# Embedding by units of time, places of their own for the first units, loads and head tiles, and a new order of all work

## The edit

The embedding's six banks hold three units of time by two halves now, and the 36 matmuls are issued as three runs of twelve, each with its own place; a run takes twelve steps of every sequence. The first tile's second matmul waits for the two activations of its unit. The places of the first two units (`PRE0_AT`, `PRE1_AT`), of the loads of the first scan unit (`LOAD0_AT`) and of each tile of the head (`HEAD_FROM`) have tables of their own, and all other places are new numbers. One wait is added: the first `conv1` of a unit waits for the `crep` of the unit before. The arithmetic is the same.

```diff
@@ -67,37 +67,52 @@
 DBANKS = 2
 CRING = 4
 
-E_SEQS = [(0, 11), (11, 22), (22, 32)]
...
-SCAN_AT = {"read": (-1.73, -1.23, -0.43, -0.1, 2.75, 3.64, 4.75, 5.31),
-           "step": (-1.12, -0.65, -0.14, 1.46, 3.05, 4.55, 4.95, 5.72), "aload": (-1.61, -1.06, 1.27, 2.78),
-           "uload": (-1.28, -0.97, 1.18, 4.78)}
-
-
...
-PRE_AT = {"hist": (-15.59,), "inx": (-12.92, -12.09, -11.59, -11.38), "conv0": (-12.3, -11.87, -11.17, -10.57),
-          "csilu0": (-11.38, -11.31, -10.38, -9.75), "conv1": (-10.06, -10.01, -9.77, -9.74),
-          "csilu1": (-9.39, -8.99, -8.98, -8.96), "ing": (-10.44, -10.05, -9.87, -9.03), "gone": (-4.08,),
-          "projn": (-7.36,), "crep": (-6.13,), "brep": (-5.52,), "zed": (-7.07,), "cb": (-6.64,), "lu": (-5.32,),
-          "sabs": (-6.73,), "sexp": (-6.52,), "sln": (-6.37,), "dt": (-5.34,), "proda": (-4.76,),
-          "storea": (-2.55, -2.42, -2.98, -3.01), "xnat": (-5.32, -4.38, -4.24), "prodb": (-4.24,), "iadd": (-2.77,),
-          "storeb": (-1.75, -1.89, -1.5, -1.3), "storei": (-0.83, -0.98, -0.79, -0.55), "w_in": (-5.71,), "w_x": (-5.12,),
-          "rows": (0.18,)}
-FIRST = 2.69
-
-HEAD_AT = {"hxt": -6.96, "hop1": -4.02, "hop2": -1.21, "hrstd0": -1.7, "hquant": 2.1, "hqt": 7.63, "hffn": 11.33,
-           "hrstd1": 15.44, "hout": 16.21}
-HEAD_GAP = 3.06
-EMB_AT = {"rowst": -4.07, "hid": -7.11, "erstd": -5.8, "enorm": -3.89, "xrstd": -1.34, "xnorm": 2.23, "xturn": 3.64}
+E_STEPS = SEQ // UNITS
+
+
+
+
+SCAN_AT = {"read": (-2.05, -1.63, -1.0, -0.13, 2.43, 2.51, 3.41, 5.04),
+           "step": (-2.04, -1.35, -0.56, -0.03, 2.44, 2.82, 4.65, 5.52), "aload": (-3.43, -2.14, 1.2, 2.17),
+           "uload": (-3.51, -2.36, 0.66, 2.25)}
+
+
...
+PRE_AT = {"hist": (-12.25,), "inx": (-11.13, -11.1, -10.81, -10.66), "conv0": (-11.12, -11.05, -10.59, -10.47),
+          "csilu0": (-10.76, -10.48, -9.67, -9.54), "conv1": (-10.4, -9.59, -9.23, -9.11),
+          "csilu1": (-9.49, -9.19, -8.72, -8.11), "ing": (-10.08, -8.29, -7.48, -4.67), "gone": (-3.5,), "projn": (-7.08,),
+          "crep": (-2.63,), "brep": (-6.5,), "zed": (-6.38,), "cb": (-3.32,), "lu": (-5.93,), "sabs": (-6.08,),
+          "sexp": (-6.02,), "sln": (-5.38,), "dt": (-5.3,), "proda": (-4.73,), "storea": (-3.81, -4.25, -3.89, -3.89),
+          "xnat": (-4.04, -3.8, -3.62), "prodb": (-3.55,), "iadd": (-2.9,), "storeb": (-3.65, -3.57, -1.79, -1.15),
+          "storei": (-1.86, -1.89, -1.73, -2.03), "w_in": (-5.58,), "w_x": (0.57,), "rows": (0.57,)}
+
+PRE0_AT = {"hist": (-54.22,), "inx": (-39.44, -38.74, -38.07, -36.8), "conv0": (-39.36, -38.65, -37.01, -36.31),
+           "csilu0": (-35.06, -34.19, -33.48, -33.29), "conv1": (-30.34, -28.58, -28.16, -26.27),
+           "csilu1": (-25.68, -25.35, -24.43, -21.95), "ing": (-26.92, -26.87, -24.73, -21.92), "gone": (-21.82,),
+           "projn": (-21.15,), "crep": (-7.04,), "brep": (-19.53,), "zed": (-19.77,), "cb": (-13.02,), "lu": (-18.18,),
+           "sabs": (-19.58,), "sexp": (-17.9,), "sln": (-16.9,), "dt": (-16.53,), "proda": (-15.19,),
+           "storea": (-24.2, -24.85, -6.24, -30.26), "xnat": (-15.65, -15.62, -14.97), "prodb": (-8.68,), "iadd": (-5.45,),
+           "storeb": (-23.02, -19.76, -15.94, -21.82), "storei": (-18.43, -2.75, -17.41, -13.42)}
+PRE1_AT = {"hist": (-25.72,), "inx": (-24.65, -22.42, -21.98, -20.22), "conv0": (-21.04, -20.49, -17.79, -14.95),
+           "csilu0": (-16.08, -15.12, -14.78, -14.53), "conv1": (-14.58, -14.45, -13.91, -13.62),
+           "csilu1": (-11.92, -11.76, -11.53, -10.94), "ing": (-29.18, -28.99, -27.78, -16.21), "gone": (-2.63,),
+           "projn": (-8.55,), "crep": (-2.21,), "brep": (-4.21,), "zed": (-8.48,), "cb": (-8.29,), "lu": (-3.54,),
+           "sabs": (-8.21,), "sexp": (-8.12,), "sln": (-4.93,), "dt": (-7.06,), "proda": (-4.39,),
+           "storea": (-5.03, -4.21, -7.24, -5.67), "xnat": (-6.39, -6.04, -5.67), "prodb": (-4.13,), "iadd": (-3.27,),
+           "storeb": (-4.8, -3.11, -2.66, -3.99), "storei": (-2.75, -3.42, -2.87, -2.73)}
+LOAD0_AT = {"aload": (-5.42, -5.03, -1.57, -1.52), "uload": (-21.2, -5.33, -1.73, -1.46)}
+
+HEAD_AT = {"hxt": 1.75, "hop1": 4.48, "hop2": 7.7, "hrstd0": 10.9, "hquant": 11.61, "hqt": 17.06, "hffn": 21.62,
+           "hrstd1": 24.92, "hout": 25.21}
+HEAD_FROM = {"tile": (-10.44, -6.57, -5.74, -1.9, -0.58, 5.33, 8.76, 14.15, 15.85)}
+EMB_AT = {"emb": -33.33, "hidden": -31.54, "rowst": -15.49, "hid": -29.2, "erstd": -29.18, "enorm": -25.41, "xrstd": -25.03,
+          "xnorm": -16.86, "xturn": -15.43}
 EMB_TILE = 2.63
-EMB_FROM = {0: -26.04, 3: -13.99, 6: -7.86}
+EMB_FROM = {0: -29.58, 3: -13.77, 6: -2.41}
 
 
 def chunks_of(c):
@@ -114,19 +129,19 @@
 
     def embed(k, tiles):
         t = EMB_FROM[tiles[0]]
+        for j in range(KP):
+            at(t + EMB_AT["emb"] + 0.15 * j if k else -60, "emb", k, j)
+        for m in range(KH):
+            at(t + EMB_AT["hidden"] + 0.1 * m if k else -59, "hidden", k, m)
         if k == 0:
-            for j in range(KP):
-                at(-60, "emb", j)
-            for j in range(2 * len(E_SEQS)):
-                at(-59, "hidden", j)
             at(t + EMB_AT["rowst"], "rowst")
         for n, c in enumerate(tiles):
             for kind in ("hid", "erstd", "enorm", "xrstd", "xnorm", "xturn"):
                 at(t + EMB_TILE * n + EMB_AT[kind], kind, *((0, c) if kind[0] == "x" else (c,)))
 
     def pre(l, i):
-        t = 8 * unit(l, i) - (0 if l or i else FIRST)
-        for kind, times in PRE_AT.items():
+        t = 8 * unit(l, i)
+        for kind, times in (PRE_AT if t > 8 else PRE1_AT if t else PRE0_AT).items():
             for m, after in enumerate(times):
                 if kind in ("w_in", "w_x", "rows"):
                     if i == UNITS - 1 and l + 1 < LAYERS:
@@ -146,8 +161,9 @@
             if c < CH:
                 at(t + SCAN_AT["step"][2 * k + gp], "step", l, c, gp)
         if c < CH:
-            at(t + SCAN_AT["aload"][k], "aload", l, c)
-            at(t + SCAN_AT["uload"][k], "uload", l, c)
+            loads = SCAN_AT if t else LOAD0_AT
+            at(t + loads["aload"][k], "aload", l, c)
+            at(t + loads["uload"][k], "uload", l, c)
 
     def post(l, c):
         first, last = (2 * (CH * l + x) + 2 for x in chunks_of(c))
@@ -165,7 +181,7 @@
                 at(last + times[c % UTILES], kind, l, c)
 
     def head(c):
-        t = 8 * LAYERS * UNITS + HEAD_GAP * c
+        t = 8 * LAYERS * UNITS + HEAD_FROM["tile"][c]
         for kind, after in HEAD_AT.items():
             if kind[:-1] == "hrstd":
                 at(t + after, kind[:-1], c, int(kind[-1]))
@@ -567,7 +583,7 @@
                     sp.dma_start(out.rearrange("h (s t) c -> t (h s) c", t=SEQ)[TS * c:TS * c + TS], x_tok[:, c, :]).then_inc(stored, 16)
 
             def first_weights():
-                sp.wait_ge(emb_full, 2 * len(E_SEQS))
+                sp.wait_ge(emb_full, KH * UNITS)
                 for l in range(2):
                     sp.dma_start(wout_sb[:, l], w_out[l]).then_inc(wout_in, 16)
 
@@ -697,14 +713,15 @@
             def item_act(item):
                 kind = item[0]
                 if kind == "hidden":
-                    k, m = divmod(item[1], KH)
-                    a, e = E_SEQS[k]
-                    act.wait_ge(emb_full, item[1] + 1)
-                    if item[1] == 0:
+                    _, i, m = item
+                    n = KH * i + m
+                    act.wait_ge(emb_full, n + 1)
+                    if n == 0:
                         act.wait_ge(emb_in, 5 * 16)
-                    nc.scalar.activation(h1T[:, m].rearrange("p (t q) -> p q t", q=SEQS)[:, a:e],
-                                         emb_ps[item[1]][:, 0:(e - a) * SEQ].rearrange("p (q t) -> p q t", t=SEQ), ACT.Silu,
-                                         bias=b1_sb[:, m:m + 1]).then_inc(emb_done, 1)
+                    nc.scalar.activation(
+                        h1T[:, m, UT * i:UT * i + UT].rearrange("p (t q) -> p q t", q=SEQS),
+                        emb_ps[n][:, 0:UT].rearrange("p (q t) -> p q t", t=E_STEPS), ACT.Silu,
+                        bias=b1_sb[:, m:m + 1]).then_inc(emb_done, 1)
                 elif kind == "rowst":
                     b = taken(act, item)
                     nc.scalar.activation(rows_t[0:LAYERS * ROW_COLS, :], dense_ps[0:LAYERS * ROW_COLS, b, 0:P],
@@ -754,6 +771,7 @@
                         act.wait_ge(conv_done, n_conv(l, i, 0, c) + 1)
                         if c == 0 and unit(l, i):
                             taken(act, ("xnat", *divmod(unit(l, i) - 1, UNITS), 2))
+                            taken(act, ("crep", *divmod(unit(l, i) - 1, UNITS)))
                     w = C_CW + (KD * v + c) * TAPS
                     nc.scalar.activation(conv_out(v, c), by_time(pads[:, v, c, HIST:]), ACT.Identity,
                                          scale=par_sb[:, l % 2, w + TAPS - 1:w + TAPS],
@@ -857,12 +875,12 @@
             def item_pe(item):
```

(21 more changed lines are left out.)

## The program it belongs to

```python
h = tok(x)                        # patches (32 x 36 tokens, 768) @ W1 + b1, silu, @ W2 + b2 -> 256
h = layernorm(h + mamba(h))       # below
h = layernorm(h + ffn(h))         # fp8 (e4m3) inputs, x @ weight.T + bias

def mamba(h):                     # H = 256, DI = 512, N = 16, A = -(1..16)
    x = ln(h, in_norm)
    for l in range(4):
        xi, res = split(ln(x) @ in_proj[l].T)
        xi = silu(xi)
        for c in range(2):
            xi = silu(causal_dwconv4(xi, conv[l, c]))
        dt_raw, B, C = split(xi @ x_proj[l].T)          # 1, 16, 16 columns
        dt = softplus(dt_raw * dt_proj_w[l] + dt_proj_b[l])
        for t in range(36):                             # state (32, 512, 16)
            s = s + dt[t] * (s * A + xi[t] * B[t])
            y[t] = s @ C[t]
        y = ln(y + xi * D[l]) * sigmoid(res)
        x = x + y @ out_proj[l].T
    return gelu(x @ op1.T + op1_b) @ op2.T + op2_b + h
```

## Where the time went without the edit

| | before |
|---|---|
| median of the runs | 857.87 us (855.0 to 862.21) |
| profiled execution | 860.68 us, span 858.9 us |
| PE busy | 737.6 us (86%) |
| DVE busy | 709.2 us (83%) |
| ACT busy | 536.8 us (62%) |
| POOL busy | 569.1 us (66%) |
| DMA in the first slice (21.5 us) | 289 GB/s |
| last chunk of the scan read out, in the chain of waits | 784.5 us |

### Profiler output for the unedited kernel

One profiled execution on the slowest core, in us unless ns is written; L12 is line 12 of the kernel. 1 busy time (PEld: TensorE's weight loads), 2 busy tenths in 40 slices (PEclk: granted clock), 3 DMA queues, 4 the chain that ended last, 5 costly groups with the idle time before them and its releaser, 6 DMA issues.

```text
span 858.9 us, 13009 instructions
## 1 busy us (share of the span) xinstructions
PE 737.6 (86%) x3887; PEld 338.4 (39%) x3887; DVE 709.2 (83%) x1158; ACT 536.8 (62%) x985; POOL 569.1 (66%) x732
## 2 busy tenths in 40 slices
PE   7676768999998999989999999899899898898782
PEld 4444413334334344353343343433533434223361
DVE  5477718989989889889799898898897988987687
ACT  0374585867868877777677778677777876113231
POOL 0274883885987968868869778599688785312233
PEclk9985769999999999999999999999999999899996
DMA  8100593883965847848739468668395594686011
GB/s 289 56 26 13 121 222 95 198 222 82 222 178 130 210 107 176 216 122 207 210 82 216 114 163 217 169 145 228 94 211 142 118 234 119 139 225 148 7 38 56
DMA packets 59785, 128.06 MB, mean 149 GB/s; under 512 B 9812, under 2 KB 15236, under 8 KB 59204
## 3 DMA queue, kind: packets, MB, share of 16 engines
q1 hardware_dynamic: 59716, 127.23, 58.8%
HBM read 74.48 MB, written 52.72 MB: 148 GB/s over the span
## 4 chain that ended last, share of the span: by engine, by line
PE 27%; POOL 26%; DVE 21%; ACT 10%; issue 8%; SPq 5%; DMA 2%; POOLq 0%; DVEq 0%; ACTq 0%
POOL pads L633 13%; POOL xi L633 4%; POOL late L648 4%; DVE late L1331 4%; PE dense_ps L911 3%; PE readout L949 3%; PE decay L963 3%; PE dense_ps L1007 3%; ACT prods L766 2%; SPq L519 2%; PE sums L988 2%; PE dense_ps L901 2%; DVE xs L1242 2%; PE dense_ps L927 2%; ACT pads L758 1%
## 5 line engine op out<-in xcount | busy, mean ns | idle before, releaser
L766 ACT ACTIVATE prods<-pads,par_sb 128x384 f32<-128x384 f32 x276 | 156.6, 608 | 25.0 <-POOL xi L633 16.6
L901 PE MATMUL dense_ps<-xT,win_sb 128*128 128x384 f32 x384 | 151.2, 521 | 20.2 <-ACT gate_sb L739 10.5
L633 POOL TENSOR_TENSOR pads<-pads,prods 128x384 f32<-128x384 f32 x138 | 149.4, 1083 | 28.6 <-ACT prods L766 15.5
L633 POOL TENSOR_TENSOR xi<-xi,prods 128x384 f32<-128x384 f32 x138 | 138.1, 1011 | 13.9 <-ACT prods L766 0.5
L1335 DVE TENSOR_TENSOR late<-inject,late 128x1024 f32<-128x1024 f32 x88 | 107.8, 1225 | 9.2
L974 PE MATMUL inject<-late,lu 28*64 28x512 f32 x768 | 111.0, 649 | 1.6 <-DVE late L1335 0.5
L1331 DVE SCALAR_TENSOR_TENSOR late<-decay,late 128x1024 f32<-128x1024 f32 x88 | 106.8, 1214 | 5.0 <-PE decay L963 4.6
L901 PEld LDWEIGHTS dense_ps<-xT,win_sb 128*128 128x128 f32 x384 | 67.7, 194 | 102.7 <-DVE xs L1289 23.7
L949 PE MATMUL readout<-late,lq 128*48 128x512 f32 x384 | 106.5, 630 | 0.8 <-DVE late L1321 0.7
L963 PE MATMUL decay<-late,cst_sb 24*64 24x512 f32 x704 | 100.2, 640 | 7.0 <-DVE late L1331 4.9
L648 POOL TENSOR_TENSOR late<-gate_sb,late 128x512 f32<-128x512 f32 x36 | 63.9, 1774 | 57.7 <-ACT late L814 57.6
(11 more groups left out here) (165 smaller groups left out, 1370.2 us busy)
## 6 DMA issues: line engine op xcount, KB each, us to landing
xd<-xs SPq DMA_DIRECT2D x48, 448.0 KB, 6.6
late<-xd SPq DMA_DIRECT2D x96, 224.0 KB
xd<-xs SPq DMA_DIRECT2D x48, 384.0 KB, 6.1
late<-xd SPq DMA_DIRECT2D x88, 192.0 KB
yd<-xs SPq DMA_DIRECT2D x48, 192.0 KB, 4.8
late<-yd SPq DMA_DIRECT2D x72, 128.0 KB, 4.2
late<-xd SPq DMA_DIRECT2D x88, 96.0 KB
win_sb<-w_in SPq DMA_DIRECT2D x4, 1024.0 KB, 7.2
```

What stands on the lines that cost most here:

```text
L633: nc.gpsimd.tensor_tensor(acc, acc, by_time(prods[:, m % CRING, :]), ALU.add).then_inc(added, 1)
L766: nc.scalar.activation(prods[:, m % CRING, :], pads[:, v, c, SEQS * k:SEQS * k + UT], ACT.Copy, scale=par_sb[:, l % 2, w + k:w + k + 1]).t ...
L901: mm = nc.tensor.matmul(dense_ps[:, b, 0:UT], win_sb[:, k, o:o + P], xT[:, k, UT * i:UT * i + UT], start=(k == 0), stop=(k == KH - 1))
```

## Forecast, written ahead of the run

The prediction took latencies to bound the kernel before the scan and TensorE once it runs. It counted 18 us saved at the start (11 embedding, 7 stores) and 1 or 2 in the middle: 858 - 19 = 839 us, range 822 to 856.

## Timing with the edit

New time over old: 1.0392, so slower.

The changed kernel takes 893.12 us in the median (891.58 to 895.65), the kernel before 860.04 us in the same comparison: a ratio of 1.0392, with a 95% interval of 1.035 to 1.0433. It is 3.9% slower; 839 us were predicted.

A forecast was written before the change was run, and what follows sets the result against it.

The forecast's parts named there:

- the middle of the scan: Scan steps, where TensorE idles 5 us in 65: deeper prefetched loads may give back 1 or 2 us, or the order lose it.
- The start: Everything before the scan runs, bound by latencies: embedding and SyncE changes together save 18 us.
- the first term of the sum: Embedding: first unit's blocks take 1.2 us instead of 3.7, other matmuls fall into holes; in_proj about 11 us earlier.
- The second term: SyncE: five stores instead of twelve before the first load, first inject about 10 us earlier; second chunk's loads limit it to 7.
- The tail: After the last scan step: keeps its length, the last store's place being 41.1 instead of 40.7.
- The rival: Second convolutions wait for crep, stalling ScalarE and GpSimd 3 us in 11 units: about 872 us; slower by over 1%: 0.07.

## Review

### Why the prediction was wrong

**Main cause.** The new places of the steady scan put one tile's clip of `y` on VectorE (SBUF to SBUF) just beside proda, GpSimd's products of two SBUF tiles. In ten of 12 units the clip runs beside proda's last product; it takes 2.28 to 3.31 us in nine of them and 1.62 us in the tenth, instead of 0.43 us. TensorE needs the PSUM bank that VectorE empties next, for the third of a unit's three transposes of `xi` (xnat), and waits 2.9 us in the mean: 32.4 us in 11 units. With the clip read from PSUM at the same place in the same order it takes 0.69 us, that wait falls to 12.6 us, and the kernel takes 873.75 us instead of 893.12. That is 19 of the 33 us lost. With the tile's statistics, and the clip in them, moved behind the products instead, it took 870.87 us.

**The step that failed: the middle of the scan.** The prediction let the order give or take 1 or 2 us between the first and the last step of the scan. This is the step that outweighs the rest. The scan took 706.1 us from the first decay update to the last, against 669.4 us before. With nothing but the new steady places and the added wait for crep put into the kernel before, it took 706.8 us, and the kernel 897.84 us. The added wait alone is no explanation: in the changed kernel with the old steady places and the wait kept, the scan from the second layer on took 495.1 us, as long as before. The prediction sized the middle by busy shares and by the loads, and never asked which VectorE and GpSimd instructions the new order sets side by side, nor what stands in front of TensorE's next bank.

**The rest of the loss.** With the hold-up gone (the clip read from PSUM), the scan still took 688.7 us. Of the 19.3 us left over before, 16.5 us are TensorE's matmuls taking longer, at a mean granted clock of 0.92 instead of 0.97. The places of this lower clock can be seen in the changed kernel, in short stretches of one unit (start:end and length in us, busy us of TensorE, its weight loads, VectorE, ScalarE and GpSimd, granted TensorE clock, DMA share, GB/s):

```profile
396.00:400.00 4.00, 3.51 (x17) 1.53 (x16) 3.90 (x5) 3.00 (x8) 3.90 (x4) 1.00 0.37 104
400.00:404.00 4.00, 1.24 (x8) 0.76 (x8) 3.93 (x3) 3.35 (x6) 3.18 (x4) 1.00 0.53 193
404.00:406.00 2.00, 0.05 (x1) 0.06 (x1) 1.84 (x5) 0.00 (x0) 1.18 (x4) 0.73 0.97 220
406.00:408.00 2.00, 1.92 (x14) 1.19 (x22) 1.99 (x4) 0.13 (x1) 1.54 (x3) 0.50 0.95 224
408.00:410.00 2.00, 2.00 (x17) 0.39 (x10) 1.97 (x3) 1.96 (x3) 0.00 (x0) 0.50 0.95 252
410.00:412.00 2.00, 2.00 (x4) 1.07 (x4) 1.91 (x2) 0.00 (x0) 0.00 (x0) 0.57 0.27 72
412.00:414.00 2.00, 2.00 (x9) 0.74 (x7) 1.88 (x6) 1.68 (x4) 0.00 (x0) 1.00 0.97 197
```

TensorE is busy for 1.24 us of four and 0.05 us of two around xnat, and then granted half its clock (1.2 of 2.4 GHz) from about 405 to 411 us, while it is fully busy: about 3 us of work lost. But taking the hold-up away did not win that back. With the clip read from PSUM the pauses at the same three transposes are shorter (0.97 and 1.29 us, one behind the other), and the lower clock follows them too:

```profile
391.00:393.00 2.00, 0.66 (x4) 0.42 (x4) 1.84 (x4) 2.00 (x3) 2.00 (x3) 1.00 0.05 21
393.00:395.00 2.00, 1.76 (x11) 1.04 (x11) 1.99 (x5) 0.00 (x1) 1.56 (x7) 0.54 0.87 176
395.00:397.00 2.00, 2.00 (x18) 0.39 (x17) 1.97 (x4) 1.91 (x3) 1.24 (x2) 0.50 0.94 250
```

Over the whole scan TensorE was busy for 625.8 us then, 4.2 us more than in the changed kernel, at the same mean clock of 0.92. With the statistics moved behind the products, where all but one of these waits for VectorE are gone, it was 614.1 us at 0.94, against 609.3 us at 0.97 before. So the lower clock comes with the new order, and moving this work changed part of it. That the three transposes, set close together with two banks between them, make the pauses is read from the trace; no run took them apart, and the cause of these 16.5 us stays open.

**The start, put at 18 us** (11 for the embedding, 7 for the stores). It gave 2.1 us at the first decay update. In_proj came 8.0 us earlier where 11 us were predicted. The prediction had the other units' embedding matmuls fall into holes, and they did not only do that: ScalarE waited 5.56 us for the third run before its second convolutions, and x_proj started 2.5 us later than before. The wait is about half of the 10.6 us lost between in_proj and x_proj; the other half was not traced. When the first store was issued, at 93.9 us against 94.2 us, the first term of the sum (11 us) was used up. The second term held at first: with fewer stores ahead of the first load, the first inject came at 109.6 us instead of 118.0 us. But the second chunk's loads were issued from 115.5 us on, behind eleven of the twelve stores (the prediction said all twelve; the last came at 121.0 us), and TensorE waited 5.57 us for them; the first decay matmul started at 124.5 us instead of 126.6 us, 2 us where 7 us were counted.

**The tail, put at its old length.** It became 2.9 us shorter, from 60.9 to 58.0 us.

**The rival, at 872 us.** It said that the second convolutions wait 3 us a unit for crep, TensorE's matmul of `xi` for the readouts, because of the added wait. Its direction and nearly its 3 us a unit came out, but by luck, for its mechanism did not: the trace of the changed kernel lists no wait of ScalarE in the scan that crep's matmul ends. Moving crep alone back to its old place made 940.47 us, which shows how closely the places hang together, and nothing for the rival.

### What to carry to other kernels

Before a reordering is judged by busy shares, lay VectorE's order beside GpSimd's and mark the pairs that both work from SBUF: here a 0.43 us instruction became 3 us, and TensorE waited behind it in nearly every unit. Look apart from that at how long TensorE is busy for the same matmuls: 16.5 us of this loss were not idle time but a lower clock, and they stayed when the waits were taken away. A total that changes with the order is best split at the first and the last step of the main loop; here that showed at once that start and head gained 5.0 us and the loop lost 36.7. Places searched as one set don't mix with those of another: half of the old set made the kernel slower than either whole.

### What the runs showed of the hardware

- A VectorE instruction from SBUF was held up beside a GpSimd product in SBUF. The clip took 0.43 us with no GpSimd work beside it; beside proda's last product it took 2.28 to 3.31 us in nine units and 1.62 us in a tenth, where the product had begun 1.0 us earlier. In the unit shown it ran from 400.52 to 403.53 us, and the product ended at 402.54 us. A scalar_tensor_tensor of two SBUF inputs at the same place had a median of 2.54 us. The same clip with its input in PSUM took 0.69 us in all 12 units, ten of them beside the product. The product took 2.35 to 2.37 us in each of these kernels. Beside GpSimd's other work in the kernel before, the clip took at most 0.92 us.
- The Trainium skill states this as a lock ("SBUF — State Buffer", section "Who interferes with whom"): a VectorE instruction in a two-port mode, which a tensor_scalar can run in, and one with two SBUF inputs beside a GpSimd instruction that reads SBUF contend with GpSimd for a pair of ports that they share, and one with at most one SBUF input outside those modes does not. The trace agrees in all three forms: 3.01 us, 2.54 us and 0.69 us.
- TensorE's two pauses around xnat were followed by its lower clock level for some 6 us (0.50 from 406 to 410 us, above), where before the same place had no such pause and a clock of 1.00 (384 to 400 us). But not every fall stands behind a pause. In the kernel before, TensorE was busy throughout the 3.5 us ahead of this one:

```profile
426.00:429.50 3.50, 3.50 (x30) 3.10 (x28) 2.32 (x4) 1.08 (x4) 2.71 (x4) 0.99 0.64 152
429.50:432.50 3.00, 3.00 (x15) 0.63 (x20) 2.92 (x5) 2.38 (x6) 1.02 (x1) 0.50 0.03 8
```
